# A top-8 attention layer of a graph network: ranking and attention merged into one stage, one head after another

**Profiler page.** How to read it: one execution, slowest core, us unless ns; L and a number is a source line. 1 busy time by engine, 2 the same in 40 slices (tenths; PEclk the granted TensorE clock), 3 DMA queues, 4 the chain that set the end, 5 groups by cost and what they waited for, 6 DMA issues and landing times. The chain is left out here.

```text
span 3805.8 us, 50786 instructions
## 1 busy us (share of the span) xinstructions
PE 2080.9 (55%) x12274; PEld 1255.8 (33%) x12275; DVE 2466.1 (65%) x6963; ACT 1004.8 (26%) x1696; POOL 2026.7 (53%) x1912
## 2 busy tenths in 40 slices
PE   3988699954661000000000001888887588788877
PEld 1434355531211000000000000666665444444436
DVE  7999754337995677777767764887875554343433
ACT  4955594000110000000000100222221244444421
POOL 2000000002775777777777772777776277777760
PEclk9999899978995555555555555899898589999998
DMA  1100000033110111111111111221212122222211
GB/s 35 67 18 2 18 0 0 17 45 50 27 34 9 15 15 16 15 15 15 15 15 15 16 15 42 53 52 53 53 53 59 56 59 65 67 65 64 68 46 41
DMA packets 129552, 131.89 MB, mean 35 GB/s; under 512 B 58241, under 2 KB 104970, under 8 KB 129322
## 3 DMA queue, kind: packets, MB, share of 16 engines
q0 software_dynamic: 58944, 77.06, 9.6%
q1 hardware_dynamic: 69998, 52.37, 5.6%
q10 hardware_dynamic: 384, 0.00, 0.0%
HBM read 109.93 MB, written 19.37 MB: 34 GB/s over the span
## 5 line engine op out<-in xcount | busy, mean ns | idle before, releaser
L1370 POOL DMA_INDIRECT rows<-ranked_rows,where x800 | 868.2, 1085 | 267.1 <-issue 243.5
L1607 POOL DMA_INDIRECT rows<-x,source x507 | 511.3, 1009 | 228.1 <-issue 221.2
L1355 PE MATMUL edges<-identb,adj 128*128 128x128 bf16 x625 | 83.0, 285 | 915.8 <-DVE mask L1411 880.7
L1817 POOL DMA_INDIRECT rows<-x,spot x435 | 421.3, 968 | 178.2 <-issue 128.0
L1723 PE MATMUL product<-whole,x_part 128*128 128x512 bf16 x1725 | 415.0, 388 | 84.7 <-DVE x_part L781 43.7
L1083 POOL MEMSET a_diag<- 128x8 f32 x1 | 0.1, 104 | 746.1 <-POOLq L112 746.1
L1623 ACT CAST whole<-weighted 128x1600 bf16<-128x1600 uint16 x184 | 276.7, 1524 | 369.1 <-DVE weighted L1636 369.0
L1355 PEld LDWEIGHTS edges<-identb,adj 128*128 (+1 forms) x625 | 65.1, 106 | 933.8 <-issue 879.3
L1418 DVE MAX8 best<-key 128x8 uint32<-128x3200 uint16 x100 | 349.5, 3495 | 14.7 <-DVE key L1415 3.5
L945 PE MATMUL acc<-hop_parts,adj 128*128 128x384 bf16 x1875 | 315.0, 332 | 25.7 <-DVE hop_parts L781 25.7
L1652 DVE TENSOR_TENSOR by_type<-by_type,sums 128x128 f32 x169 | 48.8, 289 | 354.6 <-PE sums L1712 334.4
(11 more groups left out here) (274 smaller groups left out, 4160.7 us busy)
## 6 DMA issues: line engine op xcount, KB each, us to landing
rows<-ranked_rows,where POOLq DMA_INDIRECT x800, 2.4
type_codes<-code SPq DMA_DIRECT2D x23, 400.0 KB, 2.4
weighted<-type_codes SPq DMA_DIRECT2D x23, 400.0 KB, 3.2
rows<-x,source POOLq DMA_INDIRECT x507, 2.6
rows<-x,spot POOLq DMA_INDIRECT x435, 2.6
score<-neighbour_scores SPq DMA_DIRECT2D x4, 832.0 KB, 5.3
rows<-x SPq DMA_DIRECT2D x10, 320.0 KB, 5.5
score<-neighbour_scores SPq DMA_DIRECT2D x4, 768.0 KB, 4.0
```

The costliest lines, as they stand in the source:

```text
L1370: pool.indirect_dma_start(rows[:, b, j, :], None, att.ranked[h], bass.IndirectOffsetOnAxis(ap=where[:, b, j:j + 1], axis=0))\
L1607: pool.indirect_dma_start(rows[:, k % RING, c, :], None, x, bass.IndirectOffsetOnAxis(ap=cols["source"][:, n, c:c + 1], axis=0))\
L1817: pool.indirect_dma_start(rows[:, j, c, :], None, x, bass.IndirectOffsetOnAxis(ap=spot[:, j, c:c + 1], axis=0))\
```

**Starting point.**

- median of 3 runs: 3817.25 us (3806.17 to 3819.7)
- profiled execution: 3807.82 us, its span 3805.8 us
- PE, DVE busy: 2080.9 us (55%), 2466.1 us (65%)
- ACT, POOL busy: 1004.8 us (26%), 2026.7 us (53%)
- last hop ends, first compare of `rank`: about 800 us, about 880 us
- `rank`'s last indirect write: 1169.5 us
- `attend`'s gathers: 1194.1 to 2304.8 us, 800 of them
- transposes of `attend` (L1355): 625, 285 ns each, TensorE's granted clock 0.50 to 0.53 of full from 1200 to 2200 us

**Task.**

```python
def _L1_gnn_ref(x, W, att, edge_index):   # 4 heads of 32 channels, TOP_K = 8
    h = (x @ W).reshape(N, H, C)
    loops = jnp.arange(N, dtype=edge_index.dtype)
    ei = jnp.concatenate([edge_index, jnp.stack([loops, loops])], axis=1)
    row, col = (ei[0], ei[1])
    x_i, x_j = h[row], h[col]
    a_i, a_j = (att[:, :C], att[:, C:])
    e = jnp.einsum('ehc,hc->eh', x_i, a_i) + jnp.einsum('ehc,hc->eh', x_j, a_j)
    e = jax.nn.leaky_relu(e, negative_slope=0.2)
    # of each head and row, the 8 edges with the largest e are kept
    mask = jax.vmap(lambda eh: _topk_mask_1h(eh, row, TOP_K), in_axes=1, out_axes=1)(e)
    e = jnp.where(mask, e, -jnp.inf)
    seg_max = jax.ops.segment_max(e, row, num_segments=N)
    ez = jnp.exp(e - lax.stop_gradient(seg_max)[row])
    denom = jax.ops.segment_sum(ez, row, num_segments=N)
    alpha = ez / denom[row]
    out = jax.ops.segment_sum(alpha[:, :, None] * x_j, row, num_segments=N)
    return jax.nn.elu(out.reshape(N, H * C))
...
x = _layernorm(x + _L0_gnn_ref(x, edge_index, 3125), axis=-1)
x = _layernorm(x + _L1_gnn_ref(x, L1_gnn_W, L1_gnn_att, edge_index), axis=-1)
x = _layernorm(x + _L2_gnn_ref(...), axis=-1)
x = _layernorm(x + _L3_gnn_ref(...), axis=-1)
```

**Change tried.**

`rank` and `attend` become one stage, `rank_and_attend`, with the head as the outer loop. Head 0 is compared on VectorE as before. For heads 1 to 3 ScalarE takes the sign of the score differences and its square, VectorE makes only the diagonal block of ties, and TensorE sums signs and squares. The key of an edge is now a TensorE product of a 128x128 block of `marks` with the diagonal of the rank codes, in f32 in PSUM, and VectorE takes the 8 largest of four blocks of PSUM and then of those 32. The marks are made from `adj` in the last hop (ScalarE and VectorE), stored to DRAM, and loaded again for each head into a ring of 6 tiles. Gathers of a head are issued 8 for each tile; combining is done for 5 tiles at once. `adj` is given back before the stage. The diff is cut: removed lines, declarations and arithmetic of small tiles are mostly left out.

```diff
+        self.marks = nc.dram_tensor("edge_marks", [NP, NP], BF16, kind="Internal").ap()
...
+            def store_marks(q):
+                sp.wait_ge(marked, q + 1)
+                sp.dma_start(g.marks[q * P:(q + 1) * P, :].rearrange("p (k c) -> p k c", c=P),
+                             adj[:, :, q * P:(q + 1) * P]).then_inc(marks_out, 16)
+            for q in range(TILES - 2):
+                store_marks(q)
             store_pieces(sp, x1, xin, res_ready, stored)
+            for q in range(TILES - 2, TILES):
+                store_marks(q)
+            sp.wait_ge(marks_out, 16 * TILES)
...
             act.wait_ge(degree, 2 * TILES)
             act.sem_inc(over_most, 1)
+            for q in range(TILES):
+                act.wait_ge(summed, (HOPS - 1) * TILES + q + 1)
+                if q >= 2:
+                    act.wait_ge(marked, q - 1)
+                nc.scalar.activation(under[q % 2], adj[:, :, q * P:(q + 1) * P], ACT.Relu, scale=-1.0 / 256,
+                                     bias=topk[:, :]).then_inc(under_made, 1)
             norm.scalar(act)
...
+            def mark(q):
+                dve.wait_ge(under_made, q + 1)
+                counts = adj[:, :, q * P:(q + 1) * P]
+                nc.vector.scalar_tensor_tensor(counts, under[q % 2], (257.0 - TOPK) / 256, counts, ALU.add, ALU.min)\
+                    .then_inc(marked, 1)
...
+                if t >= 1:
+                    mark(t - 1)
             norm.finish(dve, step, xin, res_ready)
+            mark(TILES - 1)
...
+CODE = 28 * 128 + 7
+def rank_and_attend(g, att, x1, x2):
...
+    BLOCKS = [(0, 7), (7, 13), (13, 19), (19, TILES)]
+    NB = len(BLOCKS)
+    DIAGONAL_AFTER = [18, 20]
...
+            def diagonals(h, k):
+                pool.wait_ge(coded, 2 * h + k + 1)
+                if h >= 2 and k == 0:
+                    pool.wait_ge(keyed, (h - 1) * TILES * NB)
+                    pool.wait_ge(added, (h - 1) * TILES)
+                for a, b in PIECES[k]:
+                    pool.affine_select(
+                        out=diagonal[:, h % 2, a:b, :].bitcast(I16),
+                        in_=code[:, a * P:b * P].rearrange("p (t c) -> p t c", c=P).bitcast(I16),
+                        compare_op=ALU.is_equal, fill=0.0, base=0, pattern=[[0, b - a], [-1, P]],
+                        channel_multiplier=1).then_inc(masked, 1)
+            def scatter(h, k):
+                pool.wait_ge(ranked, 2 * h + k + 1)
+                pool.wait_ge(rows_loaded[h % 2], 16 * (h // 2 + 1))
+                for t in range(*HALF[k]):
+                    pool.indirect_dma_start(att.ranked[h],
+                                            bass.IndirectOffsetOnAxis(ap=own_rank[:, t:t + 1], axis=0),
+                                            own_rows[:, h % 2, t, :], None).then_inc(scattered, 16)
+            for k in range(2):
+                diagonals(0, k)
             for h in range(HEADS):
...
+                for k in range(2):
+                    scatter(h, k)
+                pool.wait_ge(scattered, 16 * TILES * (h + 1))
+                for t in range(TILES):
+                    if h >= 2 and t % PIECE == 0:
+                        pool.wait_ge(used, (h - 2) * BATCHED + t // PIECE + 1)
+                    pool.wait_ge(found, h * TILES + t + 1)
+                    pool.sem_inc(pool_tick, 1)
+                    for k in range(TOPK):
+                        pool.indirect_dma_start(rows[:, h % 2, t, k, :], None, att.ranked[h],
+                                                bass.IndirectOffsetOnAxis(ap=where[:, h, t, k:k + 1], axis=0))\
+                            .then_inc(gathered[t // PIECE], 16)
+                    if h + 1 < HEADS and t in DIAGONAL_AFTER:
+                        diagonals(h + 1, DIAGONAL_AFTER.index(t))
...
+                    n = h * TILES + t
+                    if n >= RING:
+                        sp.wait_ge(keyed, (n - RING + 1) * NB)
+                    sp.dma_start(marks[:, n % RING, :, :], g.marks[t * P:(t + 1) * P, :].rearrange("p (k c) -> p k c", c=P))\
+                      .then_inc(marks_in[n % RING], 16)
+                    if t == RING - 1 and h + 1 < HEADS:
+                        load_scores(h + 1)
+                    if t == RING and h == 0:
+                        sp.dma_start(xt[:, :, :], x1.rearrange("(t p) d -> p t d", p=P)).then_inc(x_loaded, 16)
...
+            def find_ties(h):
+                for k, (lo, hi) in enumerate(HALF):
+                    for t in range(lo, hi):
+                        m = (2 * (h - 1) + k) * TILES + t
+                        dve.wait_ge(squared, m + 1)
+                        if h * TILES + t - TILES >= 2:
+                            dve.wait_ge(summed, 2 * TILES + m - (1 if t > lo else TILES - hi + lo + 1))
+                        nc.vector.scalar_tensor_tensor(tied[:, t % 2, :], squares[:, m % 2, (t - lo) * P:(t - lo + 1) * P],
+                                                       0.0, later[:, :], ALU.is_equal, ALU.mult).then_inc(ties, 1)
+            def search(h, t):
+                n = h * TILES + t
+                for p, (a, b) in enumerate(BLOCKS):
+                    dve.wait_ge(keyed, n * NB + p + 1)
+                    nc.vector.max(found_in[:, n % 2, p * TOPK:(p + 1) * TOPK], keys[p % 2][:, 0:(b - a) * P])\
+                        .then_inc(scanned, 1)
+                dve.wait_ge(scanned, (n + 1) * NB)
+                step(nc.vector.max(best[:, h, t, :], found_in[:, n % 2, :]))
+                step(nc.vector.tensor_scalar(where[:, h, t, :], best[:, h, t, :].bitcast(U32), 19, None,
+                                             ALU.logical_shift_right))
+                nc.vector.tensor_scalar(where[:, h, t, :], where[:, h, t, :], float(CODE // 8), 0.0, ALU.subtract, ALU.max)\
+                    .then_inc(found, 1)
...
+            def combine(h, q):
+                m = h * BATCHED + q
+                a, b = q * PIECE, (q + 1) * PIECE
+                top = best[:, h, a:b, :].rearrange("p t k -> p (t k)")
+                got = rows[:, h % 2, a:b, :, :]
...
+                dve.wait_ge(gathered[q], (h + 1) * BK * 16)
+                step(nc.vector.tensor_tensor(by_tile(e[:, :]), got[:, :, :, CH],
+                                             att.own[:, a:b, h].unsqueeze(2).broadcast_to([P, PIECE, TOPK]), ALU.add))
...
+            dve.wait_ge(made, 5)
+            compare()
+            for t in range(TILES):
+                search(0, t)
+            for h in range(1, HEADS):
+                find_ties(h)
+                for q in range(3):
+                    combine(h - 1, q)
+                for t in range(TILES):
+                    search(h, t)
+                    if t == 9:
+                        combine(h - 1, 3)
+                    if t == 17:
+                        combine(h - 1, 4)
+            for q in range(BATCHED):
+                combine(HEADS - 1, q)
+                finish(q)
...
+            def count_signed(h):
+                for k, (lo, hi) in enumerate(HALF):
+                    pe.wait_ge(coded, 2 * h + k)
+                    for t in range(TILES):
+                        m = (2 * (h - 1) + k) * TILES + t
+                        pe.wait_ge(squared, m + 1)
+                        sign, square = below[:, m % 2, :], squares[:, m % 2, :]
+                        for bank, a, b in spans(lo, hi):
+                            at = a - lo * P
+                            nc.tensor.matmul(banks[bank][:, 0:b - a], minus_half[:, :], sign[:, at:b - lo * P],
+                                             start=(t == 0), stop=False)
+                            if a <= t * P < b:
+                                pe.wait_ge(ties, (h - 1) * TILES + t + 1)
+                                nc.tensor.matmul(banks[bank][:, t * P - a:(t + 1) * P - a], ones[:, :],
+                                                 tied[:, t % 2, :], start=False, stop=False)
+                            behind = min(max(t * P, a), b)
+                            if behind > a:
+                                ins = nc.tensor.matmul(banks[bank][:, 0:behind - a], minus_half[:, :],
+                                                       square[:, at:behind - lo * P],
+                                                       start=False, stop=(t == TILES - 1 and behind == b))
+                            if behind < b:
+                                ins = nc.tensor.matmul(banks[bank][:, behind - a:b - a], half[:, :],
+                                                       square[:, behind - lo * P:b - lo * P],
+                                                       start=False, stop=(t == TILES - 1))
+                        ins.then_inc(summed, 1)
+            def make_keys(h):
+                pe.wait_ge(masked, sum(len(p) for p in PIECES) * (h + 1))
+                for t in range(TILES):
+                    n = h * TILES + t
+                    pe.wait_ge(marks_in[n % RING], 16 * (n // RING + 1))
```

(187 more changed lines are left out.)

217 lines of the change are left out of this document (52 added, 165 removed).

**Outcome.** New time over old: 0.973, so faster.

The kernel after takes 3712.45 us (median of 4 runs, 3708.57 to 3717.65) against 3815.77 us before (4 runs, 3806.17 to 3819.7): a ratio of 0.973, 95% interval 0.971 to 0.9751, so 103 us faster. The profiled spans are 3805.8 and 3711.3 us, 94.5 us apart.

A forecast was written before the change was run, and what follows sets the result against it. GpSimd's gathers were taken to bound attention before, and each head's chain of search, signs and codes after. A gain of 35 us there and 55 us lost in the last hop gave +20 us: 3840 us, range 3760 to 3930.

The forecast's parts named there:

- 249 us a head: Merged stage, GpSimd: 200 gathers of a head at 944 + 300 ns; with 45 for writes and diagonals, 294 us.
- 340 us a head: Merged stage: each head's chain of search 120, combines 18, signs 172, and codes, diagonals and three combines 30 us.
- 55 us for stores: Last hop: 25 stores in 256 B pieces, about 7 us each, end the phase 55 us later, 13 for VectorE's marks included.
- The gathers bound the old kernel, and will run at 944 + 300 ns: Attention: 800 gathers at 1.39 us each bound it; mean 1085 against median 944 ns blamed on VectorE's fast 16-bit passes.
- Ranking hides behind gathers: Merged stage: ranking of heads 1 to 3, before in front from about 880 to 1175 us, hides behind gathers.
- Then 355 us to the end: After head 3's codes at about 1050 us: four tiles, 25 writes, 200 gathers and a tail of 30 add about 355.
- the strongest way to a faster kernel: Last hop and gathers: stores of 256 B pieces keep pace with the marks, faster gathers come in full, 3780 us.

**Why the prediction was wrong.**

The forecast was 3840 us, slower; measured were 3712.45 us, 103 us faster than 3815.77. **The main cause of the measured gain is the pace of GpSimd's gathers.** A gather took 1085 ns in the mean before and 963 ns after; with the 0.3 us of issue, 800 of them took 1111.7 and 1008.7 us. They were slow because VectorE's 100 key passes, 1.8 us each, read two operands from SBUF: a gather that started inside such a pass took 1.90 us in the mean and not 0.94. In the kernel before, with the second operand of the key pass read from PSUM (a product in place of the AND) and the pass as long as ever, the gathers' mean was 967 ns and the kernel took 3715.29 us, 94 us less than the 3809.67 us of the kernel before measured beside it. In the new kernel the key comes out of TensorE into PSUM, and VectorE's search has one source.

The pace and the merge do not simply add up. With the pace alone the old layout came within 3 us of the new kernel, less than the 6 us between the two series of the kernel before. How the new layout would do with slow gathers throughout was not run; with 75 ANDs of two SBUF tiles put into its idle VectorE time, 46 us more of gathers cost the kernel 6 us, as GpSimd's waits took up the rest. So part of the 103 us would have been hidden in the new layout, and the merge by itself may be worth more than these figures show.

The Trainium skill, "SBUF — State Buffer", section "Who interferes with whom", says that a VectorE instruction with two SBUF inputs contends with a GpSimd instruction that reads SBUF, and that one with at most one SBUF input outside the two-port modes does not. The traces agree on the first (1.90 us beside the key pass). On the second, the mask, the maxima and the key pass from PSUM left the gathers at 0.94 us, but long f32 compares with one SBUF source stretched them to 1.76 us; no trace shows in which mode those ran.

The forecast had the faster gathers in it, 249 us a head, but let a chain of 340 us a head stand above them and added 55 us for stores. The steps that failed are the sizes of these two terms. Step by step:

- **"The gathers bound the old kernel, and will run at 944 + 300 ns": right in size, wrong in cause.** It blamed fast 16-bit passes. The mask pass is one (1825 ns for 3200 elements), and gathers ran beside it at 0.94 us. In the new kernel, 75 added maxima with one SBUF input left the mean at 961 ns; 75 ANDs with two raised it to 1020 ns. The size came out by luck: the change removes the passes under either reading.
- **"Ranking hides behind gathers": true, and worth little at the pace that the gathers had, some 22 us.** The time in front of the first gather fell from 317.8 to 113.5 us, but 182 us came between the gathers: the indirect writes of heads 1 to 3 (99 us) are GpSimd's own work and can't hide behind its gathers, and it waited 63 us for codes.
- **"340 us a head": mis-sized, the largest term.** Diagonals of heads 1, 2 and 3 were complete about 311 us apart. Two ScalarE passes and their handshakes took 3.2 us for a half of 1664 columns and 3.0 for 1536, 159 us a head and not 172: a sign pass starts 0.09 us before the end of the square in front of it (1204.05 against 1202.66 + 1.48). The search took 110 us for head 0, and 128 with two combines for the others; 120 and 138 had been said. The last diagonals of head 3, made from its codes, started 970 us after the start of the stage and not 1050: 80 us.
- **"Then 355 us to the end": right.** From head 3's diagonals (1873.9) to the next stage (2228.8) it took 355 us.
- **"The stores of the marks end the hop phase 55 us later": mis-sized.** The next stages began 24 us later, the merged one 27 us. The price rested on pieces of 132 B at 57 GB/s. The pieces of 256 B moved at 178 to 182 GB/s while the hop ran, a store landed in 5.4 us, and the stores only had to follow the marks, 3.48 us each beside the hop's own work, one every 4.6 us. That the stores might keep pace with the marks had been named as the strongest way to a faster kernel, at 3780 us.

The two terms make 108 us. Without them the sum would have been -88 us, near the -94.5 of the profiles. The range, down to 3760, was also too narrow for a sum that multiplies one chain by the heads: 10 us in a term appear three times in it.

Moving the compares of heads 1 to 3 to ScalarE did bring something: with them back on VectorE, in the merged stage, the kernel took 3736.3 us, 24 more. The 63 us of waits for the codes of these heads were gone, but the gathers lost 79 us, mostly beside the compares.

**What to carry to other kernels.**

Where GpSimd makes the descriptors of indirect DMAs, compare the mean of one with its median, and look at what VectorE runs beside the long ones. An operation with two SBUF sources cost GpSimd a third to a half of its length here (0.63 us of 1.84, 0.95 us of 1.83), and a long f32 compare with one source cost it time too. Moving one source to PSUM may be worth as much as a new stage layout, and is far less work. Before a stage is merged to hide work behind another engine, subtract what that same engine must still do for it, and the waits of the new chain; only the rest is gained.

**What the runs showed of the hardware.**

- A 16-bit `tensor_tensor` of 3200 elements took 1821 ns with one source in PSUM (a product) and 1825 with both in SBUF (an AND). The Trainium skill, "VectorE: DVE Perf Modes", section "The perf-mode tier table (the rule you actually need)", lists `tensor_tensor` with a PSUM operand at the 1x rate, which would be about 3.3 us here by the 0.96 GHz of its "Specifications", an estimate; the measurement differs and decides.
- A pass with two SBUF sources holds up the gather that starts inside it, not the one already under way: all 99 that started inside a key pass ended 0.81 to 0.85 us behind it, and none of 86 begun at least 0.33 us before a pass was stretched. In the new kernel, 75 such passes of 1.84 us cost 0.63 us each.
- In steady compares the gathers lost 26 us in some 67 us. Beside the 1.08 us passes with one f32 SBUF source alone they took 1.76 us; in a stretch where those alternate with short diagonal operations of two sources, one gather took 8.02 us.
- TensorE's granted clock was 0.50 to 0.54 of full (the level of 1.2 GHz) in two searches, where it made keys in products of 128 columns and was busy for 78.5 and 79.4 us of 128, and 0.96 to 0.97 (2.4 GHz) in the two sign stretches behind them, busy for 80.7 us of 159 and 81.6 of 160. VectorE waited only 6.0 us in all for keys, so the low clock cost almost nothing in the searches.
